# Two graph-attention layers and an edge network: which tiles' edge products carry the bias of the edges

## The chip, the cores and the metric

The kernel runs on 1 core of a Trainium2 chip. The metric is the device time of one execution in microseconds, from the runs of the unchanged kernel: median 1515.95 us of 3 runs (1513.74 to 1518.75).

## The reference, cut to what matters

There are 2500 nodes with 256 features and 40000 edges with 128 attributes and 64 distances each. Edges are sorted by their target node. Two graph-attention layers come first (4 heads, then 1 head), then a message network over the same edges, whose biases are not zero here:

```
h  = relu(layernorm(x));  x = x + gat(relu(gat(h, W1, 4 heads)), W2, 1 head)     # softmax over each node's edges
h  = relu(layernorm(x))
node_proj = h @ W_node + b_node
m1 = node_proj[src] * (dist @ W_dist + b_dist)
m2 = edge_h @ W_edge + b_edge
m  = tanh(concat([m1, m2], axis=1) @ W_comb)
s  = segment_sum(m, dst);  x = x + s / norm(s)
```

The product with W_comb splits in two: `m1 @ W_comb[:128] + edge_h @ (W_edge @ W_comb[128:]) + b_edge @ W_comb[128:]`. The middle term and the distances' product depend on no node, so they can be computed long before the third stage. The last term is one row of 256 numbers that is the same for every edge, called the edges' bias here.

## The kernel before, in words

The edges are cut into 313 tiles of 128 (the last one has 64), two tiles make a pair (157 pairs), and the pairs are spread over 176 steps: a step sums one pair's messages into one tile of 128 nodes, and each of the 19 boundaries between node tiles adds a step. Eight steps are a turn. Turns 1 to 16 run in loops, turn 0 and turns 17 to 21 are written out.

There are three stages, each a block of its own that ends before the next one starts.

1. First layer (called with "a", 4 heads). After the projection and the edges' softmax weights (`edge_weights`) comes `sum_messages`. In it GpSimd gathers one tile of 128 rows per indirect DMA (L268) into a ring of 80 tiles, DVE makes a one-hot matrix of the targets (L1683), multiplies the pair's rows by their weights in place (L1690) and adds a finished step's sum into the nodes (L1669), and PE multiplies one-hot by rows (L1652). DVE takes pair v only when GpSimd has reported it as landed, which it does in its own queue between later gathers (`Rows.report`, L262).
2. Second layer (called with "b", 1 head), the same with other weights; here the weights are in the one-hot and L1690 is not there.
3. Third stage (`edge_network`). GpSimd gathers projected rows (L1900), DVE gates them with the distances' product (L2005), PE turns them (L1949), ACT copies them out (L1912), PE multiplies by the upper half of W_comb (L1958), DVE adds the stored part and makes z (L2011), DVE makes the one-hot (L2018), ACT takes tanh (L1918), PE sums (L1972), DVE adds into the nodes (L2026).

The node-independent part is worked beside the two layers (`class Attributes`). In each step PE also turns one tile of attributes (L1487), ACT copies it (L1510), PE makes the two products (L1495 with 256 columns, L1496 with 128), ACT copies both out (L1518), and SP stores them to `parts_dram`. The first layer runs 16 tiles of this ahead of its sums (`AHEAD_A` = 2 turns), the second 8. The third stage loads the parts again, one pair per step.

Before the change the first layer works tiles 0 to 159 and the second tiles 160 to 312. The edges' bias is added in the third stage, for all 157 pairs: a bf16 product of a matrix of ones (`ones3`) and three rows (`bias3`) that together hold the bias (L1955), 512 columns wide, starts the sum in PSUM that L1958 goes on with.

On each engine the order of the work is the order in which the code is written; nothing is planned at run time. PE's order in a step of the sums is: turn the next attribute tile, sum, products. PE's order in a step of the third stage is: turn pair v+1, bias and product of pair v, sum of pair v-1. ACT's is: copy of the turned pair v+1, then tanh of pair v-1.

Of the kernel before, what the change touches and what calls it, by code (L numbers as in the profile page):

```python
# [23 lines left out]
D = 256  # L24
HID = 128
DE, DC = 128, 64
NT = (N + P - 1) // P
# [62 lines left out]
assert PER_ITER == TURN  # L90
FIRST_PART = 160

# [1343 lines left out]
class Attributes:  # L1436


    def __init__(self, k, name, first_tile, ahead):
        self.first_tile, self.ahead = first_tile, ahead  # L1440
        bytes_of_x = (NT - 1) * D - ATTRS
        if first_tile == 0:
            room = k.x[0:TE, 0:NT - 1, :].rearrange("p i c -> p (i c)")[:, bytes_of_x:]
            products = Room(k.work[:, :])
        else:
            room = k.hot[0:TE, 0:4 * ATTRS].bitcast(FP32)
            products = Room(k.hot[:, 4 * ATTRS:8 * ATTRS].bitcast(FP32))
# [43 lines left out]
    def products(self, k, pe, u, j):  # L1491
        pe.wait_ge(self.turned_out, u + 1)
        at_least(pe, self.parts_ready, u - 1)
        ea_t, ed_t = self.turned_sb[:, j % 2, 0, :], self.turned_sb[0:DC + 1, j % 2, 1, :]
        pe.matmul(self.ps_p[j % 2][:, 0:D], ea_t, k.w_edge_comb[:, :], start=True, stop=True)  # L1495
        pe.matmul(self.ps_p[j % 2][:, D:D + HID], ed_t, k.w_dist[:, :], start=True, stop=True  # L1496
                  ).then_inc(self.parts_made, 1)
# [36 lines left out]
def sum_messages(k, name, H, block, room, table_dram, acc, step_ex, rows, gathered, attributes, first_tile, tiles,  # L1534
# [30 lines left out]
    def _(sp):  # L1565
# [19 lines left out]
        body(0)  # L1585
        if first_tile > 0:
            sp.wait_ge(k.ex_used, 1)
# [11 lines left out]
        sp.wait_ge(parts_out[1], 16 * 2 * iters)  # L1599
        if first_tile > 0:  # L1600
            sp.wait_ge(x_in, 16)
# [59 lines left out]
    def _(dve):  # L1661
# [9 lines left out]
        def body(it, batch):  # L1671
            before = step_list(dve, regs, k.node_tile_before, it, NT)
            for s in range(TURN):
# [24 lines left out]
                if not isinstance(v, int) or v >= SUM_LAG:  # L1698
                    add(v - SUM_LAG, (s - SUM_LAG) % SUMS, bass.ds(before[s], 1))
                if first_tile > 0 and s == TURN - 1 and (not isinstance(it, int) or 0 < it <= NT):  # L1700

# [11 lines left out]
def attention_layer(k, name, H, x_in, sums_in, w, first_tile, tiles, gathered, inputs=None):  # L1713
# [11 lines left out]
    with k.nc.Block() as block:  # L1725
# [45 lines left out]
        step_ex = k.step_ex[:, :].rearrange("p (t h) -> p t h", h=H) if H > 1 else k.step_ex[:, 0:STEPS * 2]  # L1771
        attributes = Attributes(k, name + "t_", first_tile, AHEAD_A if first_tile == 0 else AHEAD_B)
        self_loop = edge_weights(k, name + "w_", H, block, Room(k.work[:, :]), alpha, table, step_ex, table_dram, rows, gathered,
# [18 lines left out]
def edge_network(k, table_dram, out):  # L1792
# [21 lines left out]
    with k.nc.Block() as block:  # L1814
# [128 lines left out]
        def _(pe):  # L1943
# [7 lines left out]

            def combine(v, s):
                at_least(pe, z_ready, v - 1)

                pe.matmul(ps_z[s % 2], k.ones3[:, :], bcast(k.bias3[:, :], [[0, 2], [1, D]]), start=True, stop=False)  # L1955
                pe.wait_ge(turned_out, v + 1)
                for n in range(2):
                    last = pe.matmul(ps_z[s % 2][:, n * D:(n + 1) * D], gated_t[:, s % 2, n, :], k.w_comb1[:, :],  # L1958
                                     start=False, stop=n == 1)
                last.then_inc(combined, 1)  # L1960
# [16 lines left out]

            def body(it):
                slots = step_list(pe, regs, k.msg_slot, it, MSG_RING)
                for s in range(TURN):  # L1980
# [3 lines left out]
                    if still(v, PAIRS):  # L1984
                        combine(v, s)
                    if not isinstance(v, int) or v >= PLACE_LAG:
                        scatter(v - PLACE_LAG, (s - PLACE_LAG) % TURN, slots[s])

            turn(0, 0)
            rolled_turns(pe, body)  # L1990
            slots = step_list(pe, regs[0:PLACE_LAG], k.msg_slot, STEPS // LIST, MSG_RING)
# [87 lines left out]
def graph_kernel(nc, x, src, dst, edge_attr_128, edge_attr_64, w1, att_s1, att_d1, b1, w2, att_s2, att_d2, b2,  # L2079
                 w_node, b_node, w_edge, b_edge, w_dist, b_dist, w_comb, out):  # L2080
    with ExitStack() as ctx:
# [8 lines left out]

        attention_layer(k, "a", 4, k.x, 0, k.w1, 0, FIRST_PART, NOW_A, inputs)
        attention_layer(k, "b", 1, k.nodes[:, :, 0:ROW], 4, k.w2, FIRST_PART, ET - FIRST_PART, NOW_B)
        edge_network(k, node_dram, out)
# [24 lines left out]
```

## Time and profile before

| | us |
|---|---|
| median of the 3 runs | 1515.95 |
| the profiled execution, device time | 1514.82 |
| its span, first to last instruction | 1512.8 |
| PE busy | 1246.4 (82%) |
| DVE busy | 952.9 (63%) |
| ACT busy | 504.9 (33%) |
| GpSimd (POOL) busy | 1056.4 (70%) |

Around the span lie 1514.82 - 1512.8 = 2.0 us. A row of the timeline has start, duration, engine, line, operation, what it writes and reads, how many instructions are merged in it (x4), and in brackets how long its engine stood idle before it and what ended that. PEld is the load of PE's weights, which runs beside PE. An fp32 product appears as two instructions (x2). A row of the windows has, for one stretch, each engine's busy time and its number of instructions, then the granted TensorE clock as a share of full speed.

### The profile page before, as it was taken

The numbers are of one execution on the slowest core, as the hardware profiler recorded it, in microseconds if no ns is written. First come the engines' busy times: TensorE is split into PE (matmuls) and PEld (weight loads), VectorE is DVE, ScalarE is ACT, GpSimd is POOL, SyncE is SP. The second block draws the span as 40 slices with busy tenths as digits, with TensorE's granted clock in tenths as the row PEclk, the third lists the DMA queues.
The fourth block names the chain that finished last, engine by engine and source line by source line (L and its number), as shares of the span: only waits on it lengthen the run. The fifth ranks groups of instructions, "written<-read, shape, count | busy, mean of one in ns | idle before, by whom it ended". The sixth has DMA issues, their size and how long they took to land. (4 is left out here: it accounts for less than half of the span.)

```text
span 1512.8 us, 30565 instructions
## 1 busy us (share of the span) xinstructions
PE 1246.4 (82%) x7578; PEld 974.0 (64%) x7579; DVE 952.9 (63%) x2305; ACT 504.9 (33%) x1114; POOL 1056.4 (70%) x1087
## 2 busy tenths in 40 slices
PE   2693489999888777778999899975799999999995
PEld 2492367777666555657777777754576666676763
DVE  8898466776555575475444444467566666666666
ACT  2592234343333203023333333304333333333332
POOL 5477777777777726777777777740677777777765
PEclk9896589999999998779999999997899999999998
DMA  7535588888777613569888888832476777677742
GB/s 228 178 95 142 130 240 244 251 247 248 226 217 223 185 34 74 135 194 267 241 231 245 244 244 239 241 92 100 136 207 204 202 203 206 206 202 204 208 137 68
DMA packets 242892, 288.28 MB, mean 191 GB/s; under 512 B 77354, under 2 KB 216215, under 8 KB 242079
## 3 DMA queue, kind: packets, MB, share of 16 engines
q1 hardware_dynamic: 186905, 176.99, 37.8%
q0 software_dynamic: 43008, 105.58, 26.9%
q10 hardware_dynamic: 12906, 4.81, 1.7%
q8 instruction: 37, 0.61, 0.2%
q14 instruction: 36, 0.29, 0.1%
HBM read 212.98 MB, written 74.63 MB: 190 GB/s over the span
## 5 line engine op out<-in xcount | busy, mean ns | idle before, releaser
L1652 PE MATMUL bank<-ring,work 128*128 x1408 | 387.8, 402 | 55.7 <-issue 38.1
L1900 POOL DMA_INDIRECT ring<-node_dram,tile_src x314 | 306.4, 976 | 157.0 <-issue 84.2
L268 POOL DMA_INDIRECT ring<-atable_dram,tile_src x314 | 325.2, 1036 | 95.8 <-issue 85.7
L268 POOL DMA_INDIRECT ring<-btable_dram,tile_src x314 | 302.0, 962 | 98.2 <-issue 86.6
L1652 PEld LDWEIGHTS bank<-ring,work 128*128 128x128 f32 x1408 | 244.7, 192 | 127.9 <-issue 103.4
L1669 DVE TENSOR_TENSOR nodes<-bank,nodes 128x260 f32 (+1 forms) x352 | 149.4, 424 | 189.6 <-PE bank L1652 187.0
L1972 PE MATMUL bank<-ring,work 128*128 x704 | 196.3, 403 | 9.2 <-ACT ring L1918 3.8
L1972 PEld LDWEIGHTS bank<-ring,work 128*128 128x128 f32 x704 | 119.8, 189 | 85.9 <-issue 76.4
L1958 PE MATMUL bank<-w_comb,work 128*128 128x256 f32 x628 | 162.9, 381 | 0.0
L1690 DVE TENSOR_TENSOR ring<-ring,step_ex (+1 forms) x157 | 110.5, 704 | 74.8 <-POOLq L262 74.6
L1912 ACT ACTIVATE work<-bank 128x256 f32<-128x256 f32 x157 | 60.3, 384 | 268.6 <-PE bank L1949 248.9
L1518 ACT ACTIVATE work<-bank 128x384 f32<-128x384 f32 x160 | 78.5, 491 | 206.8 <-PE bank L1496 202.8
L1518 ACT ACTIVATE hot<-bank 128x384 f32<-128x384 f32 x153 | 75.2, 491 | 192.8 <-PE bank L1496 186.2
L2011 DVE TENSOR_TENSOR work<-bank,ring 128x512 f32<-128x512 f32 x157 | 108.3, 690 | 38.4 <-PE bank L1958 36.3
L1958 PEld LDWEIGHTS bank<-w_comb,work 128*128 128x128 f32 x628 | 120.2, 191 | 15.5
L2005 DVE TENSOR_TENSOR work<-ring 128x256 f32<-128x256 f32 x157 | 67.3, 429 | 91.8 <-DMA ring<-node_dram,tile_src 89.3
L1695 DVE TENSOR_SCALAR work<-iota_n,step_dst,step_ex 128x128 f32<-128x128 f32 x352 | 109.2, 361 | 19.0 <-PE bank L1652 13.7
L1495 PE MATMUL bank<-w_edge_comb,work 128*128 128x256 f32 x320 | 102.2, 402 | 0.0
L1918 ACT ACTIVATE ring<-work 128x512 f32<-128x512 f32 x157 | 97.6, 622 | 2.5 <-DVE work L2011 2.5
L1495 PE MATMUL bank<-w_edge_comb,hot 128*128 128x256 f32 x306 | 94.2, 390 | 1.4 <-ACT hot L1510 1.4
L1255 PE MATMUL bank<-work,hot 125*128 125x100 bf16 (+1 forms) x1920 | 71.8, 195 | 21.6 <-DVE work L1352 19.2
L1255 PEld LDWEIGHTS bank<-work,hot 125*128 125x128 fp8e4 x1920 | 71.0, 100 | 22.8 <-DVE work L1352 11.0
(260 smaller groups left out, 1815.9 us busy)
## 6 DMA issues: line engine op xcount, KB each, us to landing
ring<-parts_dram SPq DMA_DIRECT2D x157, 384.0 KB
parts_dram<-work SPq DMA_DIRECT2D x80, 384.0 KB, 3.1
parts_dram<-hot SPq DMA_DIRECT2D x76, 384.0 KB
x_nodes<-in_edge_attr_dram SPq DMA_DIRECT2D x40, 256.0 KB, 4.4
hot<-in_edge_attr_dram SPq DMA_DIRECT2D x38, 256.0 KB
x_nodes<-in_edge_attr_dram SPq DMA_DIRECT2D x40, 128.0 KB, 4.6
ring<-atable_dram,tile_src POOLq DMA_INDIRECT x314, 3.8
ring<-btable_dram,tile_src POOLq DMA_INDIRECT x314, 3.9
```

What stands on the lines that cost most here:

```text
L268: pool.indirect_dma_start(self.ring[:, t % (2 * RING), :], None, table_dram, bass.IndirectOffsetOnAxis(ap=k.tile_src[:, t:t + 1], axis=0)) ...
L1255: last = pe.matmul(pick[g % PICKS][:, j, :, :], columns, parts[:, n, :, :], start=n == 0, stop=n == 2)
L1495: pe.matmul(self.ps_p[j % 2][:, 0:D], ea_t, k.w_edge_comb[:, :], start=True, stop=True)
L1518: act.activation(self.parts[:, slot, j % PAIR, :], self.ps_p[j % 2], ACT.Copy).then_inc(self.parts_ready, 1)
L1652: last = pe.matmul(ps[b], onehot[:, s % MSGS, n, :], pair[:, n * cols:(n + 1) * cols], start=n == 0, stop=n == 1)
L1669: dve.tensor_tensor(to, ps[b], to, ALU.add).then_inc(added, 1)
L1690: dve.tensor_tensor(pair, pair, bcast(weights, [[1, 2 * H], [0, D // H + 1]]), ALU.mult).then_inc(msg_ready, 1)
L1695: last = dve.tensor_scalar(onehot[:, m, n, :], k.iota_n[0:TE, :], dst[:, n:n + 1], weights[:, n:n + 1], ALU.is_equal, ALU.mult)
L1900: pool.indirect_dma_start(node[:, q % HELD, n, :], None, table_dram, bass.IndirectOffsetOnAxis(ap=k.tile_src[:, t:t + 1], axis=0)).then_in ...
L1958: last = pe.matmul(ps_z[s % 2][:, n * D:(n + 1) * D], gated_t[:, s % 2, n, :], k.w_comb1[:, :], start=False, stop=n == 1)
L1972: last = pe.matmul(ps_s[b], onehot[:, s % MSGS, n, :], pair[:, n * D:(n + 1) * D], start=n == 0, stop=n == 1)
L2011: dve.tensor_tensor(z[:, s % 2, :].rearrange("p (n c) -> p n c", n=2), ps_z[s % 2].rearrange("p (n c) -> p n c", n=2), parts[0:TE, s % HEL ...
```

## The change

`SECOND_PART` = 152 takes the place of `FIRST_PART` = 160. The first layer now works tiles 152 to 312 (161 tiles, the short last one among them), the second tiles 0 to 151 (152 tiles). The first layer's products start with a bf16 product of `ones3` and `bias3`, 256 columns wide, so its parts hold the edges' bias. The second layer's don't. The third stage adds the bias for its first 76 pairs (tiles 0 to 151) only; for the other 81 pairs L1958 starts the sum itself. PE's loop of the third stage is split for this into one loop of 8 turns with the bias, a written-out turn that has it in its first 4 steps, a loop of 7 turns without, and the written-out turns. Tests that asked for the layer by its first tile ask for the number of heads now.

```
+SECOND_PART = 152
...
     def products(self, k, pe, u, j):
         pe.wait_ge(self.turned_out, u + 1)
         at_least(pe, self.parts_ready, u - 1)
         ea_t, ed_t = self.turned_sb[:, j % 2, 0, :], self.turned_sb[0:DC + 1, j % 2, 1, :]
-        pe.matmul(self.ps_p[j % 2][:, 0:D], ea_t, k.w_edge_comb[:, :], start=True, stop=True)
+        if self.biased:
+            pe.matmul(self.ps_p[j % 2][:, 0:D], k.ones3[:, :], k.bias3[:, :], start=True, stop=False)
+        pe.matmul(self.ps_p[j % 2][:, 0:D], ea_t, k.w_edge_comb[:, :], start=not self.biased, stop=True)
...
-            def combine(v, s):
+            def combine(v, s, biased):
                 at_least(pe, z_ready, v - 1)
-
-                pe.matmul(ps_z[s % 2], k.ones3[:, :], bcast(k.bias3[:, :], [[0, 2], [1, D]]), start=True, stop=False)
+                if biased:
+
+                    pe.matmul(ps_z[s % 2], k.ones3[:, :], bcast(k.bias3[:, :], [[0, 2], [1, D]]), start=True, stop=False)
                 pe.wait_ge(turned_out, v + 1)
                 for n in range(2):
                     last = pe.matmul(ps_z[s % 2][:, n * D:(n + 1) * D], gated_t[:, s % 2, n, :], k.w_comb1[:, :],
-                                     start=False, stop=n == 1)
+                                     start=not biased, stop=n == 1 or not biased)
...
-            rolled_turns(pe, body)
+            body(0, TURN)
+
+            mixed, rest = divmod(SECOND_PART // 2, TURN)
+            with pe.Fori(1, mixed) as it:
+                body(it, TURN)
+            body(mixed, rest)
+            with pe.Fori(mixed + 1, ROLLED) as it:
+                body(it, 0)
+            for it in range(ROLLED, TURNS):
+                body(it, 0)
...
-        attention_layer(k, "a", 4, k.x, 0, k.w1, 0, FIRST_PART, NOW_A, inputs)
-        attention_layer(k, "b", 1, k.nodes[:, :, 0:ROW], 4, k.w2, FIRST_PART, ET - FIRST_PART, NOW_B)
+        attention_layer(k, "a", 4, k.x, 0, k.w1, SECOND_PART, ET - SECOND_PART, NOW_A, inputs)
+        attention_layer(k, "b", 1, k.nodes[:, :, 0:ROW], 4, k.w2, 0, SECOND_PART, NOW_B)
```

PE, one step of the first layer's sums, before (ring holds the gathered rows, work the one-hot and the turned attributes, w_dist_ext the weights of the distances):

```order
L1487 MATMUL bank<-ident,x_nodes 128x128 x2
L1652 ISA
L1652 MATMUL bank<-ring,work 128x260
L1652 ISA
L1652 MATMUL bank<-ring,work 128x260
L1495 MATMUL bank<-w_edge_comb,work 128x256
L1496 MATMUL bank<-w_dist_ext,work 128x128
```

and the same step now:

```order
L1487 MATMUL bank<-ident,x_nodes 128x128 x2
L1654 ISA
L1654 MATMUL bank<-ring,work 128x260
L1654 ISA
L1654 MATMUL bank<-ring,work 128x260
L1496 MATMUL bank<-bias,ones 128x256
L1497 MATMUL bank<-w_edge_comb,work 128x256
L1498 MATMUL bank<-w_dist_ext,work 128x128
```

One product has come in behind the sums and ahead of the tile's own two products, in each of the first layer's 161 tiles.

PE, one step of the third stage, before:

```order
L1949 MATMUL bank<-ident,work 128x128 x2
L1955 MATMUL bank<-bias,ones 128x512
L1958 MATMUL bank<-w_comb,work 128x256 x2
L1972 ISA
L1972 MATMUL bank<-ring,work 128x256
L1972 ISA
L1972 MATMUL bank<-ring,work 128x256
```

and now, in the steps of pairs 76 to 156:

```order
L1952 MATMUL bank<-ident,work 128x128 x2
L1962 MATMUL bank<-w_comb,work 128x256 x2
L1976 ISA
L1976 MATMUL bank<-ring,work 128x256
L1976 ISA
L1976 MATMUL bank<-ring,work 128x256
```

The product of 512 columns between the turned pair and the product with W_comb is gone; nothing else has moved in the step. DVE's and GpSimd's instructions stand in the same order as before in the whole program. On SP and ACT the last, short tile's load, copies and store have gone from the second layer to the first.

## Rows read from the trace of the kernel before

**Rows 1.** The page: the span.

```profile
span 1512.8 us, 30565 instructions
```

**Rows 2.** Windows: sums of the first layer (four stretches), second layer, third stage.

```profile
core 0: us, PE busy (x) PEld busy (x) DVE busy (x) ACT busy (x) POOL busy (x), PEclk, DMA share, GB/s
180.00:218.00 38.00, 28.08 (x133) 23.64 (x131) 17.67 (x48) 14.01 (x36) 29.76 (x28) 0.82 0.81 239
218.00:351.00 133.00, 126.71 (x686) 104.00 (x685) 94.00 (x209) 53.02 (x136) 103.78 (x96) 1.00 0.84 247
351.00:500.00 149.00, 123.02 (x614) 98.02 (x613) 84.36 (x181) 48.22 (x124) 113.23 (x118) 1.00 0.78 227
500.00:540.00 40.00, 27.89 (x121) 19.69 (x119) 24.77 (x56) 5.85 (x15) 31.10 (x30) 1.00 0.54 156
664.00:1004.00 340.00, 301.43 (x1521) 244.28 (x1519) 169.12 (x520) 116.12 (x298) 256.26 (x269) 0.98 0.84 240
1066.00:1469.00 403.00, 379.25 (x1690) 273.60 (x1691) 274.26 (x615) 140.32 (x309) 306.38 (x314) 0.98 0.68 197
```

**Rows 3.** Groups by line, 218 to 351 us (busy, mean ns, idle before).

```profile
L1690 DVE TENSOR_TENSOR ring<-ring,step_ex x69 | 47.9, 694 | 0.0
```

**Rows 4.** Groups by line, 351 to 500 us.

```profile
L1690 DVE TENSOR_TENSOR ring<-ring,step_ex (+1 forms) x60 | 43.2, 719 | 57.5 <-POOLq L262 57.4
```

**Rows 5.** Timeline, first layer near 256 us: gathers and L1690.

```profile
255.95 0.69 DVE L1690 TENSOR_TENSOR ring<-ring,step_ex  x1
256.01 1.45 POOL L268 DMA_INDIRECT ring<-atable_dram,tile_src  x1 [0.30 <-issue]
...
257.77 0.95 POOL L268 DMA_INDIRECT ring<-atable_dram,tile_src  x1 [0.30 <-issue]
257.81 0.69 DVE L1690 TENSOR_TENSOR ring<-ring,step_ex  x1
```

**Rows 6.** Timeline, first layer near 418 us: the same two.

```profile
417.98 0.95 POOL L268 DMA_INDIRECT ring<-atable_dram,tile_src  x1 [0.30 <-issue]
417.99 0.72 DVE L1690 TENSOR_TENSOR ring<-ring,step_ex  x1 [0.34 <-POOLq L262]
```

**Rows 7.** Timeline, first layer near 228 us: one step of PE and ACT.

```profile
227.58 0.62 PE L1495 MATMUL bank<-w_edge_comb,work 128*128 128x256 f32 x2
228.03 0.39 PE L1496 MATMUL bank<-w_dist_ext,work 65*128 65x128 f32 x2
228.26 0.38 PE L1487 MATMUL bank<-ident,x_nodes 128*128 128x128 f32 x2
...
228.48 1.04 PE L1652 MATMUL bank<-ring,work 128*128 x4
...
229.36 0.62 PE L1495 MATMUL bank<-w_edge_comb,work 128*128 128x256 f32 x2
```

**Rows 8.** Timeline, near 200 us: ACT's last work ahead, DVE's first of the sums.

```profile
199.18 0.27 ACT L1232 ACTIVATE work<-work 128x80 f32<-128x80 f32 x1
...
201.61 0.80 DVE L1431 TENSOR_TENSOR nodes<-nodes,work 128x260 f32<-128x260 f32 x2 [20.00 <-issue]
```

**Rows 9.** Timeline, third stage near 1206 us: one step of PE and ACT.

```profile
1205.80 0.38 PE L1949 MATMUL bank<-ident,work 128*128 128x128 f32 x2
1206.02 0.38 PE L1955 MATMUL bank<-bias,ones 65*128 65x512 bf16 x1
1206.22 0.38 ACT L1912 ACTIVATE work<-bank 128x256 f32<-128x256 f32 x1 [1.63 <-issue]
1206.24 1.03 PE L1958 MATMUL bank<-w_comb,work 128*128 128x256 f32 x4
1206.50 0.62 ACT L1918 ACTIVATE ring<-work 128x512 f32<-128x512 f32 x1
...
1207.28 1.13 PE L1972 MATMUL bank<-ring,work 128*128 x4
...
1208.24 0.38 PE L1949 MATMUL bank<-ident,work 128*128 128x128 f32 x2
```

**Rows 10.** Timeline, end of the third stage: the last pair, PE.

```profile
1474.49 0.38 PE L1955 MATMUL bank<-bias,ones 65*128 65x512 bf16 x1
1474.71 1.03 PE L1958 MATMUL bank<-w_comb,work 128*128 128x256 f32 x4
...
1475.58 0.59 PE L1972 MATMUL bank<-ring,work 128*128 x2
```

**Rows 11.** Timeline, end of the third stage: the last gather and its use.

```profile
1467.21 0.95 POOL L1900 DMA_INDIRECT ring<-node_dram,tile_src  x1 [0.30 <-issue]
...
1470.83 0.43 DVE L2005 TENSOR_TENSOR work<-ring 128x256 f32<-128x256 f32 x1 [0.78 <-DMA ring<-node_dram,tile_src]
```

More of the change, by code:

```diff
@@ L90 @@
 assert PER_ITER == TURN
-FIRST_PART = 160
+SECOND_PART = 152
 ATTRS = 2 * 2 * GROUP * 128
@@ L1436, with __init__ @@
 class Attributes:
[L1439 to L1443, printed above, removed]
+    def __init__(self, k, name, first_tile, ahead, in_x, biased):
+        self.first_tile, self.ahead, self.biased = first_tile, ahead, biased
+        if in_x:
+            room = k.x[0:TE, 0:NT - 1, :].rearrange("p i c -> p (i c)")[:, (NT - 1) * D - ATTRS:]
             products = Room(k.work[:, :])
@@ L1585, in _ @@
         body(0)
-        if first_tile > 0:
+        if H == 1:
             sp.wait_ge(k.ex_used, 1)
@@ L1599, in _ @@
         sp.wait_ge(parts_out[1], 16 * 2 * iters)
-        if first_tile > 0:
+        if H == 1:
             sp.wait_ge(x_in, 16)
@@ L1699, in body @@
                     add(v - SUM_LAG, (s - SUM_LAG) % SUMS, bass.ds(before[s], 1))
-                if first_tile > 0 and s == TURN - 1 and (not isinstance(it, int) or 0 < it <= NT):
+                if H == 1 and s == TURN - 1 and (not isinstance(it, int) or 0 < it <= NT):
                     dve.wait_ge(x_in, 16)
@@ L1771, in attention_layer @@
         step_ex = k.step_ex[:, :].rearrange("p (t h) -> p t h", h=H) if H > 1 else k.step_ex[:, 0:STEPS * 2]
-        attributes = Attributes(k, name + "t_", first_tile, AHEAD_A if first_tile == 0 else AHEAD_B)
+        attributes = Attributes(k, name + "t_", first_tile, AHEAD_A if inputs else AHEAD_B, inputs is not None,
+                                first_tile == SECOND_PART)
         self_loop = edge_weights(k, name + "w_", H, block, Room(k.work[:, :]), alpha, table, step_ex, table_dram, rows, gathered,
@@ L1976, in _, with body @@
             regs = [pe.alloc_register(f"e_slot{s}") for s in range(LIST)]
-            def body(it):
+            def body(it, biased):
                 slots = step_list(pe, regs, k.msg_slot, it, MSG_RING)
@@ L1984, in body @@
                     if still(v, PAIRS):
-                        combine(v, s)
+                        combine(v, s, s < biased)
                     if not isinstance(v, int) or v >= PLACE_LAG:
```

## The prediction, made before the changed kernel ran

> **What bounds the kernel now.** I read the windows first, stage by stage, then who waits for whom at one place of each stage. In all three stages GpSimd issues 314 gathers in its own rhythm and PE looks busier than it. In the windows [rows 2] divide each stretch by its gathers: 340/269 = 1.264 us a gather in the second layer, 149/118 = 1.263 in the first layer from 351 us on, 403/314 = 1.283 in the third stage, but 133/96 = 1.385 in the first layer from 218 to 351 us. The gather's own busy time says why: 256.26/269 = 0.953 us and 113.23/118 = 0.960 against 103.78/96 = 1.081. So between 218 and 351 us each gather is 0.125 us longer, 12 us in all.
>
> Two timeline pieces show where that comes from. A gather at 256.01, begun 0.06 us after L1690 had started at 255.95, takes 1.45 us. The one at 257.77, begun 0.04 us ahead of an L1690, takes 0.95 [rows 5]. At 256.01, 0.63 us of L1690 were left, and the gather was 0.50 longer than the floor of 0.95: it loses about what is left of L1690 less 0.13. From 351 us on DVE's L1690 waits for the gather queue before nearly every start (57.5 us idle for 60 of them [rows 4]) and therefore starts 0.01 us behind a gather [rows 6], where it costs nothing. From 218 to 351 us it waits for nothing but PE's pace [rows 3]: 69 steps in 133 us, 1.93 us each, against 2.77 us for a pair of gathers. DVE and PE are working off a lead of 69 - 48 = 21 pairs, unsynchronised with the gathers, and hit them.
>
> In the third stage PE is busy 94% [rows 2], which suggests that a product less there is time gained. One step says otherwise [rows 9]: the pair is turned at 1205.80, ACT's copy starts at 1206.22 and its tanh at 1206.50, ending 1207.12, and the sum L1972 starts at 1207.28. L1958 started at 1206.24 and had streamed after about 0.87 us, at 1207.11: in the last pair, where no tanh is late, L1972 follows it by exactly 1475.58 - 1474.71 = 0.87 [rows 10]. In the loop it follows by 1.04. The 0.17 us are a wait for the tanh, so the step of 1208.24 - 1205.80 = 2.44 us is set by turn, copy, tanh (1.48 us) and sum (0.96), and L1955 lies beside ACT's part of it.
>
> **First layer: 161 products are added.** Nearest row: L1955 with 512 columns takes 1206.24 - 1206.02 = 0.22 us of PE [rows 9], so 256 columns take half, 0.11 us. What speaks for more is the fp32 load of weights that must hide behind it. But in the loop L1496, two products of 128 columns with fp32 weights, takes 0.23 us (228.26 - 228.03), 0.11 each [rows 7], so such a load fits into 0.11. As upper bound I take an L1495 half, 0.22 us (0.45/2 [rows 7]). I take 0.11, from the row of the same operation.
>
> The step of the sums in a turn is 229.36 - 227.58 = 1.78 us [rows 7]; it becomes 1.89, and the mean with the turn's gap goes from 1.93 to 2.04. Both are under a pair of gathers (2.53), so PE doesn't become the bound. Two effects follow, of opposite sign.
>
> First, the lead of 21 pairs is worked off more slowly. Before: 1/1.93 - 1/2.77 = 0.157 pairs per us, 134 us, as the trace has it. After, at 1.385 us a gather: 1/2.04 - 1/2.77 = 0.129, 163 us. If each gather loses 0.125 as before, 163/1.385 x 0.125 = 14.7 us are lost in place of 12.0: +2.7 us.
>
> Second, the phase between L1690 and the gathers changes. A gather that was pushed starts again near the end of L1690, say 0.57 us after its start, where it costs nothing. The gathers behind it come 1.25 us apart. Before, L1690 starts 1.78 us apart in a turn: the next gather, at 0.57 + 1.25 = 1.82, lies 0.04 inside the next L1690 and loses some 0.5; its follower, 1.78 us later, lies just inside the next again. So it goes on hitting. After, L1690 starts 1.89 apart, and two steps, 3.77 us, are three gathers, 3.76. The next gather, at 1.82, lies 0.07 ahead of L1690, the one after it is free too, and the third stands at 0.56 again: hardly any loss until the turn's end. There DVE's and PE's gaps throw the phase, and three L1690 come close together; that can cost one push of about 0.6 us a turn, over some 12 gathers 0.05 us each. With 0.05 a gather (1.31 us): 1/2.04 - 1/2.62 = 0.109, 193 us, 147 gathers, 7.4 us lost. Against 12.0: -4.6 us. With no loss at all it would be -12 us. I take 0.05, since the turn's start is certain and the pattern within the turn hangs on 0.04 to 0.07 us.
>
> The 16 tiles ahead of the sums: PE runs there at 0.82 of its clock over the stretch [rows 2], so 16 x 0.11 to 0.22 = 1.8 to 3.5 us of PE, partly beside loads. ACT's last work ahead at 199.18 and DVE's first work of the sums at 201.61 [rows 8] shift by about 1 us. Gathers don't wait for it; it adds half a pair to the lead, 0.2 us. First layer: -4.6 + 0.2 = -4.4 us. The stretch of 500 to 540 us (1.33 a gather) stays, its turns are written out as before.
>
> The GPSIMD Engine Reference of the Trainium skill ("Specifications") says that GpSimd shares its SBUF interfaces with VectorE and names instructions with two SBUF inputs as a source of contention, as L1690 is one. By that rule alone the lead that lasts longer costs more, the +2.7 us above; that is the first rival.
>
> The Trainium skill's page "TensorE: Matmul & The Clock Gate" ("Back-to-back issue gap" and "LDWEIGHTS") gives N/2.4 + 2.5 ns between products at full clock, by which 256 columns are an estimated 0.109 us, and 107 ns for loading 128 columns, which just hides. The row's half gives 0.11, so the sum would be the same; it speaks against the 0.22.
>
> **Short last tile.** Its load and copies move from the second layer to the first, beside sums that have no other attribute tile in that step or later. The second layer loses one of 153 tiles. Nobody waits for either at the end: the attribute work ends some 30 steps ahead of the sums. 0 us, bounds -0.5 and +0.5.
>
> **Third stage: 81 products are removed.** On PE's own time that is 81 x 0.22 = 17.8 us. From the rows above ACT's chain keeps the step at 2.44: the wait ahead of L1972 grows from 0.17 to 0.39 us. L2011 and L2018 start 0.22 earlier, which may move a collision of L2018 with a gather either way; all gathers there lose (0.976 - 0.953) x 314 = 7.2 us, of which half lie in the second half, so at most -3.6 us. I take 0. At the end the last gather of 1467.21 is used at 1470.83 [rows 11], and behind it the last pair has no turn beside it, so there L1955 (1474.49 [rows 10]) is on the path: -0.2 us. The loops' split adds code but no wait; PE's queue of pairs and GpSimd's 8 pairs ahead cover a late fetch; uncovered it would be 1 to 2 us once.
>
> **Sum.** -4.4 - 0.2 = -4.6 us against the profiled execution's 1514.8 (span 1512.8 [rows 1] and 2.0 around it): 1510.2. The median lies 1.1 above that execution, so the time is 1511.3 us.
>
> **Rivals.** *The lead lasts longer and is hit as before.* Place: gathers of the first layer from 218 us to about 380. For it: collisions are in the trace, and the good phase hangs on hundredths. Against it: 1.78 is a bad ratio already. Price +2.7 + 0.2 - 0.2: 1518.7. If the product costs 0.22 the step is 2.15, the lead lasts 21/(0.465 - 0.361) = 202 us, 18.2 us are lost, +6.2: 1522. It decides from a mean gather of more than about 1.065 us in the unsynchronised stretch.
>
> *Third stage gains too.* L2018 and L2005 come earlier and the gathers fall to their pace of 1.264: 161 gathers of the second half times 0.019 to 0.03 are 3 to 4.8 us; 1507.4 with the first layer's gain. For it: GpSimd's queue, not PE's, is what L2005 waits for. Against it: PE's step with ACT's chain, 2.44 plus the turn's gap, is as long as two gathers, so PE would only fall behind.
>
> *Nothing moves.* The two effects in the first layer cancel (loss of 0.08 to 0.10 us a gather): 1515.7.
>
> **How the numbers follow.** Forecast 0.47, first rival 0.15, third stage gains too 0.11, nothing moves 0.27. A measurement tells about 0.3% (4.5 us) from no change. The forecast lies on that bound, its own range is 1507 to 1514, so half of it counts as faster; with the third rival case (0.11) and a share of larger phase gains (up to -12 us) faster is 0.44. Slower is the part of the first rival beyond 1520.5, and an unseen cost: 0.11. Same 0.45. The range of 1503 to 1519 reaches from two thirds of the largest phase gain with some of the third stage's to the first rival.
>
> **What would show it.** In the first layer's sums L1690 should begin to wait for the gather queue later than 351 us, near 400 to 420; the gathers before that should have a mean near 1.00 us, not 1.08; the last gather of the layer should start some 4 us earlier than before, and the second layer with it. In the third stage the steps of pairs 76 on should still be 2.44 us with 1.26 us between L1958 and L1972 in place of 1.04. I am wrong if the unsynchronised gathers still take 1.08, if steps of the second half are shorter than 2.4 us, or if the bias product takes over 0.15 us.

## The result, and the profile after

Over six runs the changed kernel took a median of 1502.35 us (1496.74 to 1503.56), and the kernel before, beside it on the same chip, 1517.24 us (1513.74 to 1518.75, six runs). The ratio is 0.9902 (95% interval 0.9888 to 0.9916): 14.9 us faster, where 4.6 had been forecast. The direction was right, the size was wrong, and 1502.35 lies just below the range of 1503 to 1519. The profiled execution took 1501.18 us against 1514.82.

The page of the changed kernel: span, busy times, the chain that ended last, and four groups (busy us, mean ns | idle before, its cause):

```profile
span 1499.2 us, 30785 instructions
...
PE 1234.2 (82%) x7658; PEld 964.2 (64%) x7659; DVE 947.1 (63%) x2305; ACT 504.4 (34%) x1114; POOL 1045.6 (70%) x1087
...
PE 15%; issue 5%; POOL 5%; ACT 3%; DVE 2%; DMA 1%; DVEq 0%; ACTq 0%
...
L1903 POOL DMA_INDIRECT ring<-node_dram,tile_src x314 | 303.3, 966 | 152.1 <-issue 91.7
L269 POOL DMA_INDIRECT ring<-atable_dram,tile_src x314 | 319.3, 1017 | 95.7 <-issue 85.3
...
L1976 PE MATMUL bank<-ring,work 128*128 x704 | 196.2, 403 | 26.3 <-ACT ring L1921 23.2
...
L2018 DVE TENSOR_TENSOR work<-ring 128x256 f32<-128x256 f32 x157 | 66.6, 424 | 62.9 <-DMA ring<-node_dram,tile_src 56.6
```

PE's busy time fell by only 12.2 us, although 81 products of 0.22 us went and 161 of 0.11 came, a net of 0: busy time doesn't tell what was gained. To find the 13.6 us of span, both traces are split at the first gather, the last gather and the last add into the nodes of each stage. These are the marks of before and then of after (the first gather of the first layer stands at 91.10 and 91.63):

```profile
538.99 0.95 POOL L268 DMA_INDIRECT ring<-atable_dram,tile_src  x1 [0.30 <-issue]
563.21 0.43 DVE L1669 TENSOR_TENSOR nodes<-bank,nodes 128x260 f32 x1 [0.44 <-PE bank L1652]
1003.87 0.95 POOL L268 DMA_INDIRECT ring<-btable_dram,tile_src  x1 [0.31 <-issue]
1029.29 0.43 DVE L1669 TENSOR_TENSOR nodes<-bank,nodes 128x257 f32 x1 [0.61 <-PE bank L1652]
1066.32 0.94 POOL L1900 DMA_INDIRECT ring<-node_dram,tile_src  x1 [61.50 <-DMA node_dram<-nodes]
```

```profile
533.31 0.98 POOL L269 DMA_INDIRECT ring<-atable_dram,tile_src  x1 [0.30 <-issue]
556.29 0.43 DVE L1671 TENSOR_TENSOR nodes<-bank,nodes 128x260 f32 x1 [0.44 <-PE bank L1654]
996.90 0.95 POOL L269 DMA_INDIRECT ring<-btable_dram,tile_src  x1 [0.30 <-issue]
1016.56 0.43 DVE L1671 TENSOR_TENSOR nodes<-bank,nodes 128x257 f32 x1 [0.60 <-PE bank L1654]
1054.52 0.94 POOL L1903 DMA_INDIRECT ring<-node_dram,tile_src  x1 [56.67 <-DMA node_dram<-nodes]
```

| us | before | after | difference |
|---|---|---|---|
| first layer, first gather to last | 447.9 | 441.7 | -6.2 |
| and to its last add | 24.2 | 23.0 | -1.2 |
| to the second layer's first gather | 38.3 | 38.5 | +0.2 |
| second layer, first gather to last | 402.4 | 402.1 | -0.3 |
| and to its last add | 25.4 | 19.7 | -5.7 |
| to the third stage's first gather | 37.0 | 38.0 | +1.0 |
| third stage, first gather to last add | 434.5 | 432.7 | -1.8 |

With +0.5 at the start that is -13.5. Two rows carry it: the first layer, which the forecast had, and the second layer behind its last gather, which it had not.

**The first layer.** The two windows that answer to the second and third row of [rows 2]:

```profile
core 0: us, PE busy (x) PEld busy (x) DVE busy (x) ACT busy (x) POOL busy (x), PEclk, DMA share, GB/s
218.00:351.00 133.00, 127.50 (x728) 104.30 (x727) 90.52 (x201) 51.48 (x132) 101.94 (x103) 1.00 0.87 248
351.00:500.00 149.00, 132.28 (x712) 104.04 (x711) 88.10 (x191) 50.50 (x130) 113.65 (x117) 1.00 0.81 234
```

In the same 133 us there are 103 GpSimd instructions in place of 96: a gather takes 1.00 us on the mean, not 1.09, and 12 of 102 take more than 1.0 us, where 31 of 95 did. All 31 of before start while L1690 runs, with 0.37 to 0.65 us of it left, and take 1.19 to 1.47 us; the other 64, which start outside it or with 0.16 us or less left, take 0.98 at most. DVE's multiplication has become L1692. By line, from 218 to 351 and from 351 to 425 us:

```profile
L1692 DVE TENSOR_TENSOR ring<-ring,step_ex x67 | 46.6, 696 | 0.0
```

```profile
L1692 DVE TENSOR_TENSOR ring<-ring,step_ex x33 | 23.3, 705 | 12.1 <-POOLq L263 12.1
```

Before, it waited for the gather queue from 351 us on, 57.5 us for 60 of them [rows 4], or 0.96 each. Now it waits 0.37 each up to 425 us and about 1.05 behind: DVE and PE run off their lead until some 70 us later.

**The second layer.** Before, SP's and PE's rows near 980 us:

```profile
974.75 11.38 SPq L1574 DMA_DIRECT2D parts_dram<-hot  x4
986.17 0.54 SPq L1463 DMA_DIRECT2D hot<-in_edge_attr_dram  x1
990.34 0.69 PE L1487 MATMUL bank<-ident,hot 128*128 128x128 f32 x2 [5.14 <-DMA hot<-in_edge_attr_dram]
991.22 2.08 PE L1652 MATMUL bank<-ring,work 128*128 x4 [0.19 <-issue]
```

SP's queue holds four stores of parts (L1574) and only behind them the load of the short last tile (L1463, issued at 986.17). PE, which turns that tile ahead of the next sum, stands still for 5.14 us. After the change the same wait is in the first layer:

```profile
499.12 17.57 SPq L1576 DMA_DIRECT2D parts_dram<-work  x4
516.74 0.59 SPq L1463 DMA_DIRECT2D x_nodes<-in_edge_attr_dram  x1
520.54 0.69 PE L1487 MATMUL bank<-ident,x_nodes 128*128 128x128 f32 x2 [4.77 <-DMA x_nodes<-in_edge_attr_dram]
```

and no attribute tile of the second layer waits for a load.

### The profile page after: what moved, and what is told of

The parts are those of the page before. It is cut to its first block and busy times, and to the rows that moved or that the text cites. A ratio compares the mean times of both kernels' runs of the same rounds, so it can differ in the third digit from the quotient of the medians.

```text
span 1499.2 us, 30785 instructions
## 1 busy us (share of the span) xinstructions
PE 1234.2 (82%) x7658; PEld 964.2 (64%) x7659; DVE 947.1 (63%) x2305; ACT 504.4 (34%) x1114; POOL 1045.6 (70%) x1087
## 5 line engine op out<-in xcount | busy, mean ns | idle before, releaser
L1654 PE MATMUL bank<-ring,work 128*128 x1408 | 384.7, 400 | 40.1 <-issue 24.2
L1903 POOL DMA_INDIRECT ring<-node_dram,tile_src x314 | 303.3, 966 | 152.1 <-issue 91.7
L269 POOL DMA_INDIRECT ring<-atable_dram,tile_src x314 | 319.3, 1017 | 95.7 <-issue 85.3
L1976 PE MATMUL bank<-ring,work 128*128 x704 | 196.2, 403 | 26.3 <-ACT ring L1921 23.2
L1976 PEld LDWEIGHTS bank<-ring,work 128*128 128x128 f32 x704 | 119.8, 189 | 102.5 <-issue 93.1
L1962 PE MATMUL bank<-w_comb,work 128*128 128x256 f32 x628 | 162.9, 382 | 0.0
L1692 DVE TENSOR_TENSOR ring<-ring,step_ex (+1 forms) x157 | 110.3, 703 | 53.9 <-POOLq L263 53.9
L1962 PEld LDWEIGHTS bank<-w_comb,work 128*128 128x128 f32 x628 | 113.9, 191 | 12.0
L2018 DVE TENSOR_TENSOR work<-ring 128x256 f32<-128x256 f32 x157 | 66.6, 424 | 62.9 <-DMA ring<-node_dram,tile_src 56.6
L1497 PE MATMUL bank<-w_edge_comb,work 128*128 128x256 f32 x322 | 98.0, 386 | 0.0
L1497 PE MATMUL bank<-w_edge_comb,hot 128*128 128x256 f32 x304 | 92.8, 387 | 0.3 <-ACT hot L1512 0.3
```

Source lines behind the costliest of these rows:

```text
L269: pool.indirect_dma_start(self.ring[:, t % (2 * RING), :], None, table_dram, bass.IndirectOffsetOnAxis(ap=k.tile_src[:, t:t + 1], axis=0)) ...
L1654: last = pe.matmul(ps[b], onehot[:, s % MSGS, n, :], pair[:, n * cols:(n + 1) * cols], start=n == 0, stop=n == 1)
L1692: dve.tensor_tensor(pair, pair, bcast(weights, [[1, 2 * H], [0, D // H + 1]]), ALU.mult).then_inc(msg_ready, 1)
L1903: pool.indirect_dma_start(node[:, q % HELD, n, :], None, table_dram, bass.IndirectOffsetOnAxis(ap=k.tile_src[:, t:t + 1], axis=0)).then_in ...
L1976: last = pe.matmul(ps_s[b], onehot[:, s % MSGS, n, :], pair[:, n * D:(n + 1) * D], start=n == 0, stop=n == 1)
```

## The experiments

Twelve kernels ran, in three groups. All times are medians beside runs of the kernel before in the same group (1516.44, 1514.75 and 1516.94 us). Three theories were put to the test. Theory 1: the short tile's load stalls PE, and what it costs depends on the layer. Theory 2: the first layer gains because fewer gathers start while DVE multiplies. Theory 3: ACT's chain sets the third stage's step, so its removed products bring nothing.

**e1: the short tile's load earlier, in the kernel before.** SP issues the load ahead of the last two pairs' stores:

```
                 if not isinstance(n, int) or n + 2 < 2 * iters:
                     load(n + 2, g)
+                elif g == 0 and has_last:
+                    sp.wait_ge(turned, GROUP * (2 * iters - 1))
+                    attributes.load_last(k, sp)
...
         if has_last:
-            sp.wait_ge(turned, GROUP * (2 * iters - 1))
-            attributes.load_last(k, sp)
```

> The kernel before, with one edit: the second layer's short last tile is loaded before the stores of the last two pairs of parts, not behind them. Theory 1 (PE is what the end of the second layer waits for, and its 5.1 us wait for that load at 990 us delays the end): PE's wait goes below 1 us, the time from the second layer's last gather to its last L1669 falls from 25.4 to about 20 us, total -5 to -6 us against before. Rival (the sums at the end wait for gathers, the tile's load is hidden): the wait goes but the end stays, total within 1 us of before. The first layer and the third stage stay as before in both.

Measured: 1511.21 us, ratio 0.9964 (0.9954 to 0.9973), -5.2 us. From the last gather to the last add of the second layer it took 19.9 us, not 25.4. PE's rows where the wait of 5.14 us had been:

```profile
988.86 0.39 PE L1496 MATMUL bank<-w_dist_ext,hot 65*128 65x128 f32 x2
989.23 0.41 PE L1487 MATMUL bank<-ident,hot 128*128 128x128 f32 x2
990.13 1.13 PE L1653 MATMUL bank<-ring,work 128*128 x4 [0.49 <-issue]
```

The wait is gone, and with it a third of the whole gain, in a kernel that has nothing else of the change. From 985 us to the last add PE waits for no load and for no gather.

**e5: the same edit in the changed kernel.** There the short tile is in the first layer.

> The changed kernel with one edit: SP loads the short last tile ahead of the last two pairs' stores and not behind them. The kernel before gained 5.2 us by the same edit, since there PE's wait of 5.14 us stood in the second layer, whose sums go at PE's pace. Theory 1 (the change's unforeseen gain is that this wait has moved to the first layer, where gathers set the pace and catch up): PE's wait of 4.77 us near 520 us goes, and the time hardly moves: 1500.5 to 1502.5, at most 1 us below the changed kernel. Rival (the first layer pays for the wait too, so the gain was something else): 4 to 5 us faster, about 1497.5.

Measured: 1500.37 us, ratio 0.9906 (0.9875 to 0.9936), against 0.9902 for the change itself: nothing. The load is issued at 504.60, PE's next turns follow without a wait, and the layer is no shorter: 440.9 us between first and last gather and 25.1 behind it, against 441.7 and 23.0. In that layer DVE and with it PE wait for gathers anyway, 17.2 us in 12 waits of L1690 between 500 and 545 us of before, so PE catches up on a stall. In the second layer PE waits for almost none; the row has the total, the number of waits and the longest:

```profile
engine line waited for: us in total, times, longest us
PE bank L1652 <- POOLq L262: 3.4, 5, 0.7
```

That is all that PE waited for gathers between 655 and 985 us of before (L262 is where GpSimd reports them). Theory 1 stands: much the same wait costs 5.2 us in one layer and nothing measurable in the other.

**e2: the change without the bias's move.** The split at tile 152 and the short tile in the first layer, but the bias product stays in the third stage for all pairs.

```
-        if self.biased:
-            pe.matmul(self.ps_p[j % 2][:, 0:D], k.ones3[:, :], k.bias3[:, :], start=True, stop=False)
...
+            rolled_turns(pe, lambda it: body(it, TURN))
```

> The change without the bias: the first layer works tiles 152 to 312 and the second 0 to 151, but the bias stays in the third stage for all 157 pairs and no product is added in the first layer. Theory 1: only the stall of the last tile moves, from the second layer, where it costs about 6 us, to the first, where the sums wait for gathers and it costs 0 to 1: total -5 to -6 us against before, the first layer's last gather at 539 +- 2 us, gathers of 218 to 351 us still 1.08 us each. Rival (all of the gain is the bias product's doing): total within 1 us of before.

Measured: 1508.86 us, ratio 0.9948 (0.9932 to 0.9965), -7.6 us. PE's wait (4.88 us) is at 527.14, in the first layer, and the gathers of the first layer are as slow as before (1.094 us on the mean from 218 to 351 us). The two edits beside the bias are thus half the gain. From e1 5.2 of the 7.6 us are the stall. The other 2.4 are not settled. The second layer also works one tile less. In e1 the steps behind the last attribute tile take about 1.05 us each and a step with a tile 1.8 to 2.1, so I estimate 1 us for that tile. But in this layout the time from its first gather to the third stage's was between 454.8 and 460.9 us in seven executions.

**e4: the change with the third stage's work put back.** For pairs 76 to 156 a product of 512 columns, whose result is overwritten, stands where the change removed the bias product.

```
+                else:
+                    pe.matmul(ps_z[s % 2], k.ones3[:, :], bcast(k.bias3[:, :], [[0, 2], [1, D]]), start=True, stop=True)
```

> The changed kernel, with the 512-column product back in the third stage for pairs 76 to 156, overwritten by what follows. Theory 3 (the step is set by turn, ACT's copy, ACT's tanh and the sum, 2.44 us): steps stay 2.44 us, L1962 to the sum 1.04 in place of 1.26, total +0.2 to +2 us against the changed kernel, from collisions of the one-hot with gathers only. Rival (PE's time counts in the third stage): 81 x 0.22 us = up to +17.8, at least +5 us.

Measured: 1501.68 us, ratio 0.9913 (0.9893 to 0.9932), within the error of the change. First gather to last add of the third stage: 433.3 us against 432.7. From L1962 to the sum it takes 1.04 us in e4 and 1.26 in the changed kernel, and eight steps take 20.5 to 20.6 us in both. So the 17.8 us of PE's time that the change takes out of the third stage are worth nothing measurable. e4 and e2 ran side by side. They differ by the bias product of the first layer and by how PE's loop of the third stage is split, and that stage takes 433.3 us in both. The medians differ by 1501.68 - 1508.86 = -7.2 us (the two ratios give -5.3), and the traces show 7.0 us from the first gather of the first layer to its last add (463.5 against 470.5). That is what the added product brings.

**e9: L1690 cut short, in the kernel before.** It multiplies 65 of a pair's 520 columns, so the rest stay unweighted and the result is another one.

```
-                        dve.tensor_tensor(pair, pair, bcast(weights, [[1, 2 * H], [0, D // H + 1]]),
+                        dve.tensor_tensor(pair[:, 0:1, :], pair[:, 0:1, :], bcast(weights[:, 0:1], [[1, 1], [0, D // H + 1]]),
```

> The kernel before with DVE's multiplication of a pair's rows by their weights (L1690) cut from 520 columns to 65 in the first layer; the other rows stay unweighted. Theory 2 (the slow gathers between 218 and 351 us are gathers that start while L1690 runs): their mean falls from 1.087 to 0.96 us, gathers of the layer take some 12 us less (436 us in place of 447.9, first to last) and the whole about 12 us less, 1502 to 1505. Rival (they are slow from the DMA traffic, whose share is 0.84 there, or from other DVE work): mean stays above 1.04, time 1512 to 1516.

Measured: 1500.42 us, ratio 0.9906 (0.9886 to 0.9926), which is -14.3 us (the medians differ by 16.5). The window and the group of all gathers of the layer:

```profile
218.00:351.00 133.00, 126.38 (x681) 103.33 (x680) 62.14 (x204) 52.84 (x137) 101.29 (x105) 1.00 0.87 256
```

```profile
L268 POOL DMA_INDIRECT ring<-atable_dram,tile_src x314 | 308.9, 984 | 95.7 <-issue 90.8
```

At the same PE busy time and a higher DMA share (0.87) the stretch has 105 GpSimd instructions, and its gathers a mean of 0.973 us. The rival, that DMA traffic slows them, falls. From first to last gather the layer takes 431.5 us, 16.4 less than before, and the whole time falls by nearly as much: the first layer's gathers are on the path. The loss was larger than the 12 us that I had counted, since the stretch from 500 us on also pays (1.070 us a gather before, 0.956 here). The Trainium skill's "GPSIMD Engine Reference" ("Specifications") says that GpSimd shares its SBUF interfaces with VectorE and that VectorE instructions with two SBUF inputs contend for them. L1690 is one, and e9 agrees: 0.11 us a gather between 218 and 351 us.

**e10, e3, e11, e8: how wide a product.** In the kernel before, a product that is overwritten, of 128, 256, 384 or 512 columns, ahead of each tile's own products in the first layer only. e3 as an example:

```
+        if self.first_tile == 0:
+            pe.matmul(self.ps_p[j % 2][:, 0:256], k.ones3[:, :], k.bias3[:, 0:256], start=True, stop=True)
```

> The kernel before, with a product of 256 bf16 columns added ahead of each attribute tile's products in the first layer and overwritten by them; it adds work and does nothing else. Theory 2 (step of 1.89 us in place of 1.78 keeps the gathers out of step with L1690): gathers of 218 to 351 us about 1.00 us each in place of 1.08, last gather of the first layer 4 to 7 us earlier, total -4 to -7 us against before, though PE does 17 us more. Rival (more work costs or is hidden, the first layer's gain came from the other tiles): total 0 to +5 us.

> The kernel before with a product of 512 columns added ahead of each tile's own products in the first layer; its result isn't used. It leaves the third stage and the short tile as they were. The same edit with 256 columns gave first-layer gathers of 443.5 us (first to last) against 447.9. Theory 2 (what counts is the phase between L1690 and the gathers, so the gain isn't ordered by PE's extra work): the step within a turn goes from 1.78 to 2.00 us, where the next gather at 1.82 us lies 0.18 ahead of L1690, but the following ones come to lie inside the next; lost is again nearer to before, about 446 to 449 us of gathers, time 1515 to 1518. Rival A (PE's slower pace alone helps, as DVE hits less often per us): still fewer losses than with 256 columns, gathers 439 to 442 us, time 1511 to 1513. Rival B (a longer lead that is hit as before): +6.2 us, 1521 to 1523.

> The kernel before with a product of 128 columns (0.05 us) added ahead of each tile's own in the first layer, its result not used; everything else as before. With 0, 256 and 512 columns the gathers of the layer took 447.9, 443.5 and 446.2 us. Theory 2 (phase): the step within a turn is 1.84 us, and the next gather, 1.82 us behind the last start, lies 0.02 us ahead of L1690: on the edge, about half of the gain, 444 to 447 us; time 1513 to 1516. Rival (one smooth curve with its best at 256): the same 445 to 446, so this point tells less than the next.

> The same with 384 columns (0.16 us): the step is 1.94 us. Counted through for turns of 8 steps, theory 2 has the best point here, since in two steps, 3.89 us, three gathers of 1.25 have ended 0.13 us earlier and none starts inside L1690: 440 to 442 us for the layer's gathers, time 1511 to 1513. Rival A (a smooth curve through 443.5 and 446.2): 444 to 446 us. Rival B (a longer lead that is hit as before): +4 us on 447.9.

| columns | time, us | ratio (95%) | first to last gather | gathers over 1.0 us, 218 to 351 us |
|---|---|---|---|---|
| none (before) | | 1 | 447.9 | 31 of 95 |
| 128 (e10) | 1514.06 | 0.9984 (0.9968 to 0.9999) | 442.1 | 11 of 101 |
| 256 (e3) | 1514.4 | 0.9985 (0.9973 to 0.9997) | 443.5 | 13 of 101 |
| 384 (e11) | 1515.82 | 0.9994 (0.9976 to 1.0012) | 442.7 | 24 of 101 |
| 512 (e8) | 1514.44 | 1.0001 (0.9986 to 1.0016) | 446.2 | 38 of 98 |

More work on PE makes the gathers faster at every width, and no ratio shows a slower kernel, so the rival of a lead that is hit as before falls.

But the fine structure is not as I had counted it. One reason stands in the traces. DVE's one-hot instruction (L1683 in before, 0.41 us) has two SBUF inputs as well, and gathers hit it too: in e8 22 of the 38 long gathers, and in e11 13 of the 24, start while the one-hot runs and not L1690, and nearly all of these lose 0.06 to 0.24 us. I had counted L1690 alone. 0.05 us of extra work (e10) brings the whole effect, where I expected half; 384 columns are no better than 128. Of the theory, "before is an unusually bad ratio of step to gather, and a small shift leaves it" stands; the counting of hundredths within a turn does not.

Of the 4 to 6 us fewer between the gathers the totals show, by their ratios, 2.4 us (e10), 2.3 (e3) and 0.9 (e11), while in the changed kernel's layout the product brought 7.2 (e4 against e2). In e3, e8 and e11 the first gather came at 93.0 to 94.3 us in place of 91.1, in code that the edit doesn't touch; but it came at 92.8 and 93.0 in e4 and e12 too. The second layer loses nothing in three of the four: from its first gather to the third stage's it took 464.9 to 465.6 us in e3, e8 and e10 and 464.8 before (472.5 in e11, whose profiled execution was one of its slowest, 1520.51 us). Why the totals show less than the gathers is open; with one trace of each kernel, layout and scatter can't be told apart.

Those lengths say one thing more: between the second layer's first and last gather lie 399.0 to 402.8 us in before, e3, e8, e9 and e10, yet the way to the third stage's first gather stays at 464.8 to 465.6. The gathers don't set the length of that layer.

**e6, e7, e12: tanh ahead of the copy.** Theory 3 says that ACT's copy of the next pair, which stands ahead of tanh, keeps PE waiting. e6 swaps the two in the changed kernel; e7 has the early load of e5 beside it; e12 is e6 with e4's product put back.

```
-                    if still(v + 1, PAIRS):
-                        copy_turned(v + 1, s + 1)
                     if (not isinstance(v, int) or v > 0) and still(v - 1, PAIRS):
                         tanh(v - 1, s + 1, (TURN * third + s - 1) % MSG_RING)
+                    if still(v + 1, PAIRS):
+                        copy_turned(v + 1, s + 1)
```

First one step of the changed kernel:

```profile
1301.71 0.38 PE L1952 MATMUL bank<-ident,work 128*128 128x128 f32 x2
1301.93 1.03 PE L1962 MATMUL bank<-w_comb,work 128*128 128x256 f32 x4
1302.13 0.38 ACT L1915 ACTIVATE work<-bank 128x256 f32<-128x256 f32 x1 [1.53 <-PE bank L1952]
1302.41 0.62 ACT L1921 ACTIVATE ring<-work 128x512 f32<-128x512 f32 x1
...
1303.19 1.13 PE L1976 MATMUL bank<-ring,work 128*128 x4 [0.23 <-ACT ring L1921]
...
1304.15 0.38 PE L1952 MATMUL bank<-ident,work 128*128 128x128 f32 x2
```

The step is still 1304.15 - 1301.71 = 2.44 us, as in [rows 9]. The bias product is gone, and a wait of 0.23 us for tanh stands in its place.

> The changed kernel with one edit in the third stage: ACT takes tanh of pair v-1 ahead of the copy of the turned pair v+1, in place of behind it. Theory 3 (ACT's chain of turn, copy, tanh and sum sets the step of 2.44 us, so PE's product less brings nothing): the sum no longer stands behind the copy, the step falls below 2.44 us and the stage goes at the gathers' pace of 2.51 to 2.53 us a pair: 8 steps in 20.1 to 20.2 us against 20.5, over 20 turns 6 to 8 us: 1494 to 1496. Rival (PE's own stream, or DVE's chain of gate and z, sets the step): no change, 1501 to 1503, or slower by the copy that now waits for a late tanh, up to +8 us (0.05 us a step).

> Both edits on the changed kernel: tanh ahead of the copy in the third stage, and the short tile's load ahead of the last stores. Theory: the two don't touch each other, and the load's share is 0 to 1 us, so it stands within 1 us of the version with tanh first alone, 1494 to 1496. Rival: 4 to 5 us below it.

> The changed kernel with tanh ahead of the copy in the third stage, and in that stage an overwritten product of 512 columns in pairs 76 to 156, where the change has removed the bias product, so PE does there what it did before the change. Theory 3b (with ACT's chain out of the way the gathers set the pace, PE's own 2.27 us a step are under their 2.52): the product costs nothing here either, within 1.5 us of the version without it (1494.6). Rival (now PE is next, so the removed product is worth something at last): 2 to 4 us slower, about 1497.5; up to 81 x 0.22 = 17.8 if nothing hides it.

e6 took 1494.62 us, ratio 0.9872 (0.9845 to 0.9899); e7 1496.20, ratio 0.9896 (0.9857 to 0.9935); e12 1500.29, ratio 0.9898 (0.9875 to 0.9921). Beside e5 in the same group (1500.37) e6 is 5.7 us faster and e7, which differs from it by the swap alone, 4.2; the intervals of e5 and e7 overlap, so the trace has to carry the reading. From the page of e6, the chain and two groups:

```profile
POOL 13%; DMA 8%; issue 5%; DVE 3%; PE 2%; DVEq 0%; ACT 0%
...
L1976 PE MATMUL bank<-ring,work 128*128 x704 | 192.7, 398 | 7.4 <-ACT ring L1921 2.3
...
L2018 DVE TENSOR_TENSOR work<-ring 128x256 f32<-128x256 f32 x157 | 67.0, 427 | 131.8 <-DMA ring<-node_dram,tile_src 131.1
```

The sums' idle time falls from 26.3 to 7.4 us. DVE's wait for landed gathers doubles from 62.9 to 131.8 us, and the chain that ended last runs through gathers (POOL 13%, DMA 8%), not through PE (15%). The bound has moved to the gathers, as theory 3 says: in e6, e7 and e12 the last add comes 32.6 to 32.8 us behind the last gather, where it was 33.6 to 41.6 with the copy first. The size fell short: the stage went from 432.7 us (433.0 in e5) to 430.0 in e6 and 428.4 in e7, 3 to 4.6 us for the 6 to 8 expected. And all of it lies in the first half. From the stage's first gather to the turn of pair 76 it took 201.1 us in the changed kernel, 202.2 in e5 and 197.4 in e6 and e7; from there to the last add 231.6 and 230.8, against 232.6 and 231.0.

First gather to last add of the third stage, over all runs:

| us | bias product for all pairs | for 76 pairs |
|---|---|---|
| copy ahead of tanh | 434.5 before; 434.0 to 434.5 in e1, e3, e8 to e11; 433.3 in e2 and e4 | 432.7 after, 433.0 in e5 |
| tanh ahead of copy | 432.7 in e12 | 430.0 in e6, 428.4 in e7 |

With the copy first the product is worth 0.3 to 0.6 us in the same layout, and that includes the -0.2 at the end. With tanh first e12's stage is 2.7 and 4.3 us longer than e6's and e7's, which looks like the rival of e12. But 1.7 us of that lie ahead of the turn of pair 76, where the three kernels run the same instructions (199.1 against 197.4), and the mean gather of the stage, 0.973 us against 0.965 and 0.960, makes 2.5 and 4.1 us over 314. So the difference is in the gathers, and that the product costs PE's time there is not shown. The intervals of e12 and e6 overlap. Either way it is far from 17.8, so most of the product lies beside other work.

## Why the prediction was wrong

**The step that failed.** It is the part on the short last tile: "Nobody waits for either at the end: the attribute work ends some 30 steps ahead of the sums. 0 us, bounds -0.5 and +0.5". The measured term is -5.2 us (e1). I had read the sum's order at the end of the layer and not the row of the tile itself: PE's wait of 5.14 us stands in the trace of before. Taken as a wait, it would have been priced by whether PE has slack there. That needed the second half of the error: "In all three stages GpSimd issues 314 gathers in its own rhythm and PE looks busier than it" was taken to mean that the gathers pace all three. They pace the first layer (e9). In the second PE works off pairs that have long landed: it waits 3.4 us for gathers between 655 and 985 us, and nearly all of the time that it stands still comes out at the end (e1), while the same wait in the first layer costs nothing (e5). The 25.4 us from the last gather to the last add don't tell the two apart, since the first layer has 24.2: at the last gather some 23 of the 176 steps are still to come in either.

**The first layer, direction and mechanism right, size too small.** Forecast -4.4 us. From e4 against e2 the added product brings -7.2; in the trace the layer is 6.2 us shorter between first and last gather and 1.2 us behind. The start of L1690's waits (forecast 400 to 420 us, found at about 425) and the mean gather (forecast near 1.00 us, found 1.000) came as stated, and e9 shows the collision as the cause. The term that was mis-sized is the loss by collisions, forecast to fall from 12.0 to 7.4 us and found, summed over the gathers from 218 us to 351, as 12.9 before and 5.1 after. The choice of 0.05 us of loss a gather rested on "the pattern within the turn", and the widths (e10, e11) show that this pattern was not understood.

**The product's own price.** Forecast 0.11 us. 16 attribute steps went from 31.1 to 32.1 us, 0.06 a step, under both the forecast and its bound. On PE itself the product takes the 0.11: L1496 starts at 227.73 and L1497 at 227.84 in the changed kernel. But before, two of the seven steps within a turn took 1.86 us and the others 1.75 to 1.78; now all take 1.87 or 1.88. So the product lengthens five of them by about 0.1 us and two hardly at all.

**The third stage.** Forecast 0 and -0.2. The step of 2.44 us and the 1.26 us between L1962 and L1976 (1303.19 - 1301.93) came as stated, and e4 confirms the zero. The trace's -1.8 us for the stage is not the product's: e2, with all products, has 433.3 us.

**The rivals.** The longer lead that is hit as before is refuted by the mean gather and by all four widths. "Third stage gains too" gave 1507.4 by another path and is refuted by e4. "Nothing moves" fails on the total.

**The account.** -5.2 (e1) and the unsettled -2.4 make the -7.6 of e2; with -7.2 for the first layer's product and about 0 for the third stage that is -14.8, against -14.9 measured. So close a fit is partly luck: by the ratios instead of the medians the terms are -5.5, -2.4 and -5.3, and 1.7 us are left over, within the intervals. The range ended at 1503 because the two ends given to the short tile were 0.5 us each. A bound taken from the trace's own wait would have reached below 1500.

## What to carry to other kernels

When work moves from one stage to another, look for its own waits in the trace, and ask in each stage whether the waiting engine has slack there: the same stall of 5 us was free beside gathers and on the path behind a backlog. Read the pace of a stage from what the working engine waits for, not from which queue ticks regularly: 57.5 us for the gather queue in 149 us of the first layer, 3.4 in 330 of the second. And before an engine's work is cut, see whether its next instruction waits for another engine's queue: swapping two instructions on ACT gave the fastest kernel here (1494.62 us) and took 3 to 4.6 us off a stage in which 17.8 us less work on PE had brought nothing measurable.

## What the runs showed of the hardware that I had not expected

Both stalls of PE cost it more than their length. The windows of before round the wait at 985 to 990 us, and of after round the one at 516 to 520:

```profile
985.00:990.00 5.00, 0.20 (x2) 0.01 (x1) 0.63 (x3) 0.49 (x1) 3.79 (x4) 1.00 0.77 214
990.00:995.00 5.00, 4.47 (x15) 3.48 (x16) 0.94 (x3) 0.88 (x2) 3.80 (x4) 0.66 0.40 105
```

```profile
515.00:520.00 5.00, 0.77 (x6) 0.52 (x4) 2.70 (x7) 0.49 (x1) 4.08 (x4) 0.92 0.66 191
520.00:525.00 5.00, 4.46 (x13) 3.61 (x14) 2.02 (x5) 0.87 (x2) 3.78 (x5) 0.50 0.38 99
```

After the wait the granted clock is 0.66 and 0.50 over 5 us, so PE is at its lower level (1.2 GHz, half of 2.4) for part or all of them; before it, PE had stood still for 5.14 and 4.77 us. The Trainium skill's "TensorE: Matmul & The Clock Gate" ("Loop structure matters more than you think") shows a loop in which PE waits long for a DMA between products and then runs cold, at half clock; both stalls here agree, with 0.66 and 0.50. The sum at 991.22 took 2.08 us where the one of e1 at 990.13 took 1.13. With that 0.95 and the 0.30 of the product behind it (0.89 against 0.59) the wait of 5.14 us is worth about 6.4 us on PE; the second layer's end shows 5.5 of them.

A gather is longer when it starts inside DVE's multiplication of 520 columns, by about what is left of that less 0.13 us: 1.19 us with 0.37 left, 1.47 with 0.65, and 0.97 to 0.98 with 0.16 left. Cutting the multiplication to 65 columns took 16.4 us off 314 gathers, 0.05 each. A few hundredths of a us of extra work per step on a third engine moved a third of that.
